# Score matmuls in fixed row halves, alternating, and shift rows sent from ScalarE's queue

### Which function is being tuned?

```python
x = x + layernorm(attn_A(layernorm(x)))            # softmax(q k^T / sqrt(128)) v, 16 heads of 8
n1 = ln(layernorm(x)) * g + b
scores = einsum('mbhtk,mbhsk->mbhts', q, kk) / sqrt(8)      # m = 0, 1: the kinds B0 and B1
ctx = einsum('mbhts,mbhsk->mbthk', softmax(scores), v)
# then mixed by a router, added, normalised, two of eight experts, added, normalised
```

### What was edited?

The stacks of queries and keys become one tensor, so that one DMA loads both. Every attention's 48 product rows lie in a half of the partitions (0 to 47 or 64 to 111) that depends on its kind, and kind A is loaded into both halves; scores contract over 48 rows and shifted scores over 50. In every slot the two kinds of score matmul use opposite halves, and they alternate by the half q of the queries. The stacks are no longer cleared. The DMA that brings the shift rows is issued by ScalarE, one head after ScalarE has written them.

```diff
-SHIFT = 126
+STACK = 48
+SCORE_ROWS = {"A": 0, "B0": 0, "B1": 64}
+SHIFTED_ROWS = {"A": 64, "B0": 0, "B1": 64}
+STACK_LOADS = {"A": 6, "B0": 3, "B1": 3}
...
-        qs = [sb(f"qs{i}", [128, H, T], BF16) for i in range(3)]
-        ks = [sb(f"ks{i}", [128, H, T], BF16) for i in range(3)]
+        qks = [sb(f"qks{i}", [128, 2, H, T], BF16) for i in range(3)]
+        qs = [both_of[:, 0] for both_of in qks]
+        ks = [both_of[:, 1] for both_of in qks]
...
             def ones_rows(i):
-                sp.dma_start(ks[i][SHIFT:SHIFT + 2, :, :], onerow[:, :].rearrange("p (h n) -> p h n", h=H)).then_inc(ones_in, 16)
+                for base in (0, 64):
+                    sp.dma_start(ks[i][base + STACK:base + STACK + 2, :, :],
+                                 onerow[:, :].rearrange("p (h n) -> p h n", h=H)).then_inc(ones_in, 16)
-            def shift_rows(k, kind, off, half):
-                i = place(kind, k, off)
-                wait(sp, shift_out, 2 * i + half + 1)
-                sp.dma_start(qs[ring3(kind, k, off)][SHIFT:SHIFT + 2, half * HALF:(half + 1) * HALF, :],
-                             shiftrow[:, half, :]).then_inc(shift_in[half], 16)
...
-                for c, n in RUNS:
-                    for dst, first in ((qs, 0), (ks, 6 - n)):
-                        sp.dma_start(dst[r][KD * c:KD * (c + n), :, :],
-                                     scratch[r, first:first + n].rearrange("c d h n -> (c d) h n")).then_inc(stacked[r], 16)
+                for base in sorted({SCORE_ROWS[kind], SHIFTED_ROWS[kind]}):
+                    for c, n in RUNS:
+                        start = scratch[r]
+                        two = bass.AP(start.tensor, start.offset, [[H * T, KD * n], [(6 - n) * KD * H * T, 2], [1, H * T]])
+                        sp.dma_start(qks[r][base + KD * c:base + KD * (c + n), :, :, :].rearrange("p j h n -> p j (h n)"),
+                                     two).then_inc(stacked[r], 16)
...
-            def scores(k, kind, off, h):
+            def scores(k, kind, off, h, q):
+                i, r, base = place(kind, k, off), ring3(kind, k, off), SCORE_ROWS[kind]
+                if q == 0:
+                    if h == 0:
+                        pe.wait_ge(stacked[r], 16 * loads_done(kind, k, off, 1))
+                    wait(pe, s_max, 16 * i + h - 1)
+                last = pe.matmul(s_ps[h % 2][:, q * T:(q + 1) * T], qs[r][base:base + STACK, h, q * 128:(q + 1) * 128],
+                                 ks[r][base:base + STACK, h, :], start=True, stop=True)
+                if q == QT - 1:
+                    last.then_inc(s_ready, 1)
+            def shifted_scores(k, kind, off, h, q):
+                i, r, base = place(kind, k, off), ring3(kind, k, off), SHIFTED_ROWS[kind]
+                if q == 0:
+                    if h % HALF == 0:
+                        pe.wait_ge(shift_in[h // HALF], 16 * (i + 1))
+                    wait(pe, e_done, 16 * i + h - 1)
+                last = pe.matmul(e_ps[h % 2][:, q * T:(q + 1) * T], ks[r][base:base + STACK + 2, h, q * 128:(q + 1) * 128],
+                                 qs[r][base:base + STACK + 2, h, :], start=True, stop=True)
+                if q == QT - 1:
+                    last.then_inc(e_ready, 1)
...
-                    if attend and real(k, attend[1]):
-                        shifted_scores(k, *attend, h)
-                    if maxima and real(k, maxima[1]):
-                        scores(k, *maxima, h)
+                    for q in range(QT):
+                        if attend and real(k, attend[1]):
+                            shifted_scores(k, *attend, h, q)
+                        if maxima and real(k, maxima[1]):
+                            scores(k, *maxima, h, q)
...
+            def send_shift(k, kind, off, half):
+                i = place(kind, k, off)
+                top = SHIFTED_ROWS[kind] + STACK
+                act.wait_ge(shift_out, 2 * i + half + 1)
+                act.dma_start(qs[ring3(kind, k, off)][top:top + 2, half * HALF:(half + 1) * HALF, :],
+                              shiftrow[:, half, :]).then_inc(shift_in[half], 16)
...
-                "B0": [(2, save_shift, "B0", 0, 1), (5, save_heads, "A", 2, 1), (10, save_v, "A", 3),
-                       (11, save_shift, "B1", 0, 0), (11, save_heads, "B0", 0, 0), (12, route_exp, 1)],
+                "B0": [(2, save_shift, "B0", 0, 1), (3, send_shift, "B0", 0, 1), (5, save_heads, "A", 2, 1), (10, save_v, "A", 3),
+                       (11, save_shift, "B1", 0, 0), (12, send_shift, "B1", 0, 0), (11, save_heads, "B0", 0, 0), (12, route_exp, 1)],
...
-            def clear(stack):
-                dve.memset(stack[:, :, :].bitcast(U32), 0).then_inc(zeroed, 1)
```

More of the change, by code:

```diff
@@ L150, in turn3, with loads_done @@
     return PLACE[(kind, k + off)] // 3 if known(k) else k + off + {"A": -2, "B0": 1, "B1": 1}[kind]
+def loads_done(kind, k, off, own):
+    if known(k):
+        n = PLACE[(kind, k + off)]
+        return sum(STACK_LOADS[INSTANCES[m][0]] for m in range(n % 3, n + own, 3))
+    if kind == "A":
+        return 6 * (turn3(kind, k, off) + own)
+    return 3 * (turn3(kind, k, off) + own) + 3
 def before(kind, k, off):
@@ L272, in sandwich_kernel @@
         passed = {e: sem(f"passed_{e}") for e in ("dve", "pool", "sp")}
-        zeroed = sem("zeroed")
         ones_in = sem("ones_in")
@@ L398, in store_parts @@
                 alone(sp, passed["sp"])
-                wait(sp, stacked[r], 96 * turn3(kind, k, off))
+                wait(sp, stacked[r], 16 * loads_done(kind, k, off, 0))
                 sp.dma_start(scratch[r].rearrange("c d h n -> (d h) c n"), parts[r][:, :, :]).then_inc(parts_out[r], 16)
@@ L416, in run_slot @@
             def run_slot(k, slot):
-                name, attend, maxima, _last = slot
-                bring = NEXT.get(name)
-                if attend and real(k, attend[1]):
-                    shift_rows(k, *attend, 1)
-                if name in ("A", "B1"):
-                    if maxima and real(k, maxima[1]):
[L423 to L438, removed]
+                bring = NEXT.get(slot[0])
+                if bring and real(k, bring[1]):
+                    store_parts(k, *bring)
+                    stack_heads(k, *bring)
             NEXT = {"B0": ("B0", 1), "B1": ("B1", 1), "A": ("A", 4), "first B0": ("B0", 1), "first B1": ("B1", 1),
@@ L444, in _ @@
                 store_parts(0, "A", b)
-                sp.wait_ge(zeroed, 2 * b + 2)
                 stack_heads(0, "A", b)
             sp.wait_ge(onerow_set, 1)
-            sp.wait_ge(zeroed, 6)
             for i in range(3):
                 ones_rows(i)
-            shift_rows(0, "A", 0, 0)
             store_parts(0, "A", 2)
-            shift_rows(0, "A", 0, 1)
             stack_heads(0, "A", 2)
[L455 to L458, removed]
             for p in range(3):
@@ L467, in _ @@
                 stack_heads(0, kind, 0)
-            shift_rows(0, "B0", 0, 0)
             store_parts(0, "A", 3)
@@ L775, in _ @@
                     pe.wait_ge(row3_in, 16 * 3)
-                if slot[0] == "maxima A0":
-                    pe.wait_ge(zeroed, 6)
                 if slot[0] == "attend A0":
-                    pe.wait_ge(ones_in, 16 * 3)
+                    pe.wait_ge(ones_in, 16 * 6)
                     pe.wait_ge(const_in, 16 * 7)
@@ L941, in _ @@
                 "maxima A0": [(8, save_qk, "A", 2, 0), (8, save_qk, "A", 2, 1), (8, save_qk, "A", 2, 2),
[L942 to L947, removed]
+                              (8, save_v, "A", 2), (12, save_shift, "A", 0, 0), (13, send_shift, "A", 0, 0)],
+                "attend A0": [(2, save_shift, "A", 0, 1), (3, send_shift, "A", 0, 1), (8, save_norm_x, 3), (9, save_heads, "A", 0, 0),
+                              (11, save_shift, "A", 1, 0), (12, send_shift, "A", 1, 0)],
+                "attend A1": [(2, save_shift, "A", 1, 1), (3, send_shift, "A", 1, 1), (4, save_heads, "A", 0, 1), (12, save_heads, "A", 1, 0),
+                              (13, save_shift, "A", 2, 0), (14, send_shift, "A", 2, 0)],
+                "attend A2": [(1, save_shift, "A", 2, 1), (2, send_shift, "A", 2, 1), (1, scale_inner, 0), (3, save_norm1, 0),
                               (4, save_heads, "A", 1, 1), (5, save_qk, "B0", 0, 0), (5, save_qk, "B0", 0, 1),
@@ L952, in _ @@
                 "maxima B0": [(2, save_norm1, 1), (4, save_qk, "A", 3, 0), (4, save_qk, "A", 3, 1),
-                              (7, save_qk, "A", 3, 2), (9, route_exp, 0), (11, save_shift, "B0", 0, 0),
+                              (7, save_qk, "A", 3, 2), (9, route_exp, 0), (11, save_shift, "B0", 0, 0), (12, send_shift, "B0", 0, 0),
                               (12, save_qk, "B0", 1, 0), (13, save_qk, "B0", 1, 1), (13, save_qk, "B0", 1, 2)],
-                "first B1": [(3, save_shift, "B1", 0, 1), (4, save_heads, "B0", 0, 1), (5, save_qk, "B1", 1, 0),
```

(41 more changed lines are left out.)

### Where does the old version spend its time?

One profiled execution on the slowest core, in us unless ns is written; L12 is line 12 of the kernel. 1 busy time (PEld: TensorE's weight loads), 2 busy tenths in 40 slices (PEclk: granted clock), 3 DMA queues, 4 the chain that ended last, 5 costly groups with the idle time before them and its releaser, 6 DMA issues.

```text
span 941.5 us, 25099 instructions
## 1 busy us (share of the span) xinstructions
PE 854.9 (91%) x7652; PEld 506.5 (54%) x7652; DVE 721.6 (77%) x1865; ACT 633.5 (67%) x1384; POOL 263.9 (28%) x412
## 2 busy tenths in 40 slices
PE   3687599999999999999999999999999997878995
PEld 2343255555555556555556555555555553534885
DVE  7684688878888878888887878787978785753666
ACT  2167277777778777777777777777777765647652
POOL 5102423232324232323233333323222122100233
PEclk9999799999999999999999999999999999989999
DMA  5423543534253433434343342534344223220011
GB/s 151 89 36 110 110 76 74 81 69 83 53 90 62 86 66 78 75 68 83 69 73 79 68 85 51 92 58 77 63 83 73 53 53 68 51 36 3 12 39 40
DMA packets 56533, 65.17 MB, mean 69 GB/s; under 512 B 5723, under 2 KB 50396, under 8 KB 51868
## 3 DMA queue, kind: packets, MB, share of 16 engines
q1 hardware_dynamic: 56482, 64.52, 36.2%
HBM read 42.69 MB, written 20.97 MB: 68 GB/s over the span
## 4 chain that ended last, share of the span: by engine, by line
PE 67%; DMA 14%; DVE 6%; issue 6%; ACT 3%; POOL 2%; DVEq 1%; SPq 1%; POOLq 0%; ACTq 0%
PE e_ps L729 18%; PE o_ps L747 18%; PE s_ps L719 15%; DMA qs<-shiftrow 10%; PE miscX L645 3%; PE miscY L670 3%; DMA ks<-part_scratch 3%; PE miscX L710 2%; DVE rowmax L1060 2%; PE miscY L657 2%; PE miscY L676 2%; PE miscX L701 1%; ACT probs L846 1%; DMA part_scratch<-parts 1%; PE o_ps L803 1%
## 5 line engine op out<-in xcount | busy, mean ns | idle before, releaser
L1060 DVE TENSOR_REDUCE rowmax<-s_ps 128x2 f32<-128x512 f32 x768 | 515.0, 685 | 155.9 <-PE s_ps L719 149.9
L846 ACT ACTIVATE probs<-e_ps 128x512 f32<-128x512 f32 x768 | 445.2, 597 | 193.6 <-PE e_ps L729 188.5
L719 PE MATMUL s_ps<-ks,qs 126*128 126x256 bf16 x1536 | 301.2, 278 | 31.8 <-DMA ks<-part_scratch 23.8
L729 PE MATMUL e_ps<-qs,ks 128*128 128x256 bf16 x1536 | 298.6, 276 | 15.2 <-DMA qs<-shiftrow 10.6
L747 PE MATMUL o_ps<-probs,vext 128*32 128x256 f32 x3072 | 246.1, 392 | 0.1
L729 PEld LDWEIGHTS e_ps<-qs,ks 128*128 128x128 bf16 x1536 | 118.4, 98 | 156.6 <-ACT probs L846 83.3
L719 PEld LDWEIGHTS s_ps<-ks,qs 126*128 126x128 bf16 x1536 | 148.7, 99 | 65.3 <-DVE rowmax L1060 20.8
L747 PEld LDWEIGHTS o_ps<-probs,vext 128*32 128x32 f32 x3072 | 60.6, 108 | 82.1 <-issue 77.1
L355 POOL TENSOR_TENSOR rest<-qk,parts 128x512 f32<-128x512 f32 x46 | 54.0, 1175 | 135.7 <-ACT parts L879 135.7
L363 POOL TENSOR_TENSOR parts<-rest,parts 128x512 bf16<-128x512 f32 x46 | 53.3, 1159 | 3.7
L531 POOL TENSOR_SCALAR var_epsa<-mva 128x2 f32<-128x2 f32 x16 | 3.5, 220 | 152.2 <-DVE mva L1111 152.2
(11 more groups left out here) (127 smaller groups left out, 860.3 us busy)
## 6 DMA issues: line engine op xcount, KB each, us to landing
part_scratch<-parts SPq DMA_DIRECT2D x48, 384.0 KB, 2.6
qs<-part_scratch SPq DMA_DIRECT2D x48, 192.0 KB
ks<-part_scratch SPq DMA_DIRECT2D x48, 192.0 KB
qs<-part_scratch SPq DMA_DIRECT2D x48, 128.0 KB
ks<-part_scratch SPq DMA_DIRECT2D x48, 128.0 KB
qs<-part_scratch SPq DMA_DIRECT2D x48, 64.0 KB
ks<-part_scratch SPq DMA_DIRECT2D x48, 64.0 KB
out<-result SPq DMA_DIRECT2D x16, 128.0 KB, 1.8
```

The costliest lines, as they stand in the source:

```text
L719: last = pe.matmul(s_ps[h % 2][:, q * T:(q + 1) * T], qs[r][0:SHIFT, h, q * 128:(q + 1) * 128], ks[r][0:SHIFT, h, :], start=True, stop=True)
L729: last = pe.matmul(e_ps[h % 2][:, q * T:(q + 1) * T], ks[r][:, h, q * 128:(q + 1) * 128], qs[r][:, h, :], start=True, stop=True)
L846: act.activation(probs[:, h, :], e_ps[h % 2][:, :], ACT.Exp).then_inc(e_done, 1)
L1060: dve.tensor_reduce(rowmax[:, h // HALF, :, h % HALF:h % HALF + 1], s_ps[h % 2][:, :].rearrange("p (q n) -> p q n", q=QT), AX_X, ALU.max). ...
```

### How long did it take before?

| | before |
|---|---|
| median of 3 runs (lowest to highest) | 944.82 us (942.15 to 946.71) |
| profiled execution, its own time | 943.48 us |
| span of the profiled execution | 941.5 us |
| TensorE matmul busy | 854.9 us (91%) |
| TensorE weight load busy | 506.5 us (54%) |
| VectorE busy | 721.6 us (77%) |
| ScalarE busy | 633.5 us (67%) |
| GpSimd busy | 263.9 us (28%) |
| DMA queue 1 | 64.52 MB, 36.2% of 16 engines |
| mean granted TensorE clock | 0.986 of full speed |

### What was expected?

The prediction took TensorE's supply of score matmuls, head after head, to bound the kernel. From 944.8 us it took 55 (overlap), 10 (shift-row wait) and 5 (start) and added 20 (ScalarE's issues): 895 us, range 850 to 950.

### What happened to the run time?

Change in run time: +17.0%.

The changed kernel took 1,105.37 us (median of 4, 1,103.19 to 1,107.70) against 944.81 us: a ratio of 1.170, 95% interval 1.167 to 1.174, so 160.6 us slower. Its profiled execution took 1,104.8 us, with a span of 1,102.6 us. Where executions of one kernel fell into faster and slower ones, the time given is the median of all, and the ratio is that of the faster ones.

The account below looks back on a forecast made before the run.

Parts of the forecast that it names:

- TensorE's supply is what the other two engines run behind: Between 300 and 700 us nothing is saturated; VectorE and ScalarE wait 65.4 and 83.7 us for TensorE's score matmuls.
- The halves overlap: Score matmuls of the two kinds, in opposite row halves, overlap in pairs, freeing at most 0.21 us a head, 164 us overall.
- A third of the overlap's saving, 55 us, is cashed: Of at most 164 us freed on TensorE over 768 heads, a third, 55 us, shortens the run.
- About 10 us of TensorE's wait for the shift rows goes: Shift rows' DMA no longer stands behind stores and loads in SyncE's order, so about 10 us of TensorE's wait goes.
- ScalarE's issues cost 20 us: 96 shift-row DMA issues of 0.63 us, now on ScalarE, are 60 us, of which a third, 20 us, may show.
- The start gains 5 us; the doubled loads matter there: The start loses six VectorE clears but gains doubled loads for kind A: 5 us in favour.
- The rival: Halves don't overlap, or tiling changes drain TensorE; with ScalarE's 60 us of issues, about 970 us; slower by over 0.5%: 0.15.

### Why was the prediction wrong?

The kernel was forecast at 895 us, within 850 to 950, and took 1,105 us. The main cause of the measured outcome is that TensorE waits for the shift rows, because the change loads kind A's stacks twice: the load grows from 768 KB to 1,536 KB, the 8 KB of shift rows that TensorE needs next are issued while it is in flight, and they land after 12.1 us instead of about 5.2 us. TensorE stands still for 8.3 us once in every three slots, and three slots last 58.1 us instead of 49.4 us. Over the whole kernel TensorE's idle time before the shifted matmuls, for shift rows, grew from 10.6 us to 152.5 us, and its busy time came out the same (854.9 and 854.4 us), though only on balance, since half clock makes matmuls longer and the overlap puts two in the time of one. The kernel before with the second copy added, and nothing else, was 107 us slower (1,053.5 us); part of that is the time of six more issues on SyncE's queue, 1.5 us in the wait looked at.

The second cause is the short contraction: the kernel before with 48 and 50 rows instead of 126 and 128, and nothing else changed, took 1,040 us, a ratio of 1.096. A part of it is the middle of the run, where the clock is full and three slots last 51.2 us instead of about 49 us, by an estimate some 30 us in all; the rest goes with long stretches at half clock at both ends. The two causes alone sum to about 200 us, more than the 160 us measured. They don't add up simply: with the second copy taken out of the changed kernel and nothing else changed, TensorE's idle time for shift rows fell by 122 us, but the time only by 22 us, to 1,083 us, because the clock was now at half for long stretches (and nothing overlaps in the slots that attend A).

- "TensorE's supply is what the other two engines run behind": right. After, it is so more than before: ScalarE waited 132.9 us of 400 us for the shifted scores, before 83.7 us.
- "The halves overlap": right. The two kinds start 0.01 us apart. The Trainium skill, page "TensorE: Matmul & The Clock Gate", section "Part 3: Packing small matmuls — row/col tiling", says that matmuls placed in different parts of the array run concurrently; the trace agrees.
- "A third of the overlap's saving, 55 us, is cashed": too high, as far as runs tell. With halves, kind A loaded once and the shift rows sent by SyncE in the old order, TensorE does 925 and 936 matmuls in 100 us at full clock (400 to 500 and 600 to 700 us); with 48 rows and no halves it does 888 to 898 between 300 and 700 us, and the kernel before 920 to 930. So in the steady part the overlap, in two slots of three, gives back about the 4% that the 48 rows take, and leaves nearly nothing over. The two kernels also differ in their merged loads, so it isn't shown to be the overlap's alone.
- "About 10 us of TensorE's wait for the shift rows goes": this is the step that failed. The wait of the shifted matmuls grew from 10.6 us to 152.5 us. The forecast looked at the place of the shift rows in SyncE's order, and not at the bytes in flight ahead of them. The kernel before with only the shift rows moved to ScalarE's queue took 942.5 us; so the queue's part was harmless, and worth about 4 us. The Trainium skill, page "DMA: Bandwidth & Descriptors", section "Issuing engines are not separate DMA queues", says that transfers of every issuing engine run on the same 16 DMA engines and interleave there. The trace agrees: sent from ScalarE's queue, the shift rows still took 12.1 us to land behind a load from SyncE's.
- "ScalarE's issues cost 20 us": too high. Each takes 0.62 us, as forecast, but the kernel with the move alone was not slower, and ScalarE waits for shifted scores a good part of the time.
- "The start gains 5 us; the doubled loads matter there": the doubled load was seen and priced at the start only. It is paid at every third slot. At the start too the first scores begin at 35.9 us instead of 29.3 us.
- The granted clock was no term of the sum, and no reason was given for leaving it out. Its mean fell from 0.986 to 0.868. Part follows the stalls: it went to half during an 8.3 us stall and stayed there for between 5 and 6 us of work. Part needs no stall: with 48 rows TensorE was busy for all of 40 us at half clock, where the kernel before ran at full clock.
- The rival named a loss at changes of tiling, 0.1 to 0.2 us each. That mechanism was right: 0.15 us (0.37 against 0.22 us) at the step from a full-array matmul to one of 50 rows, which fits the 4% fewer heads at full clock. Its other condition, that halves do not overlap, did not hold, and it lacked the two larger costs.

That SyncE now issues loads too early, the first theory after the result, fell as well: with the old order restored the changed kernel took 1,144 us, and in the kernel before the shift rows already stood behind kind A's load. How the 160 us divide between stall, clock and changes of tiling is not settled. Taking out the second copy was worth about 150 us with the old order of issue and 22 us with the shift rows sent by ScalarE, because the kernel with single loads and ScalarE's queue spent longer stretches at half clock; why it did is not shown. Nor is it shown why fewer rows go with a lower clock.

### What carries over to other kernels?

A small transfer that an engine needs next is priced by the bytes in flight ahead of it, on whatever queue it is sent; before doubling a load, find the small transfer behind it and the slack it has. Shortening the contraction was not free here even though each matmul takes the same time at full clock (269 to 276 ns): look at the granted clock in the stretches after idle time, and hold it against the length of one matmul, since the record can be wrong at the start. Where a layout change buys overlap, time the shorter rows without the overlap first.

### What did the runs show of the hardware?

- At full clock two matmuls in opposite row halves, of 48 and 50 rows, start 0.00 to 0.01 us apart, and the next pair starts 0.12 us later, which is what one matmul of 128 rows takes.
- 8 KB issued 5.2 us after the first of 1,536 KB of loads landed after 12.1 us, and 3.7 us after the first of 768 KB after 5.2 us. From the queue of another engine it was no different in kind (12.1 us, against 14.3 us from the loads' own queue).
- With 48 and 50 rows in the score matmuls, the granted clock stayed at half through 40 us in which TensorE was never idle; with 126 and 128 rows it was full in the same stretch. From about 220 to 860 us it was full with 48 rows too.
- The granted clock on record can be wrong at the start. It is 1.00 between 30 and 40 us in every profile here, while plain score matmuls there take 366 to 411 ns on average, against 269 to 274 ns at full clock later. In one kernel it is still 1.00 at 80 to 120 us, with score matmuls of 417 ns.
- Score matmuls of 50 rows behind a pair of full-array float32 transposes start 0.37 us after it, those of 128 rows 0.22 us. Behind a pair of bf16 transposes of 16 columns it is 0.21 us in both kernels.
